# Gathered keys turned by pairs of groups, with the queries kept on lower and upper partitions

**Trace summary.** One profiled execution on the slowest core, in us unless ns is written; L12 is line 12 of the kernel. 1 busy time (PEld: TensorE's weight loads), 2 busy tenths in 40 slices (PEclk: granted clock), 3 DMA queues, 4 the chain that ended last, 5 costly groups with the idle time before them and its releaser, 6 DMA issues. The chain is left out here.

```text
span 1236.5 us, 26826 instructions
## 1 busy us (share of the span) xinstructions
PE 1117.2 (90%) x8622; PEld 900.2 (73%) x8622; DVE 1018.3 (82%) x2024; ACT 693.9 (56%) x1773; POOL 569.6 (46%) x953
## 2 busy tenths in 40 slices
PE   5999999999667789798998998989968999999998
PEld 4788888887355567587777776868756788888886
DVE  7799999999477787988887889874327899999998
ACT  5655555555435556656556665565756555555554
POOL 4233343342234646766557677477734233332331
PEclk9999999999756889899999999999977999999999
DMA  2567667765021111110111111011001667677764
GB/s 55 118 143 161 146 140 157 153 144 117 27 47 38 38 38 38 37 39 5 38 39 38 36 40 38 5 39 39 4 10 27 142 141 160 143 144 157 153 141 97
DMA packets 87482, 101.12 MB, mean 82 GB/s; under 512 B 57760, under 2 KB 71264, under 8 KB 79456
## 3 DMA queue, kind: packets, MB, share of 16 engines
q1 hardware_dynamic: 86336, 99.41, 36.3%
q10 hardware_dynamic: 1056, 0.52, 0.2%
HBM read 97.40 MB, written 2.51 MB: 81 GB/s over the span
## 5 line engine op out<-in xcount | busy, mean ns | idle before, releaser
L355 ACT ACTIVATE silu_f<-bank 128x512 f32<-128x512 f32 x264 | 158.2, 599 | 246.3 <-PE bank L528 246.1
L245 POOL CAST whi_f<-raw_f 128x256 fp32r<-128x256 f32 (+1 forms) x132 | 77.6, 588 | 356.1 <-issue 266.7
L526 PE MATMUL bank<-xhi_f,whi_f 128*128 128x512 f32 x528 | 209.9, 398 | 5.8 <-DVE act_f L446 4.4
L528 PE MATMUL bank<-xhi_f,wlo_f 128*128 128x512 f32 x528 | 209.5, 397 | 0.0
L527 PE MATMUL bank<-xlo_f,whi_f 128*128 128x512 f32 x528 | 208.4, 395 | 0.0
L466 DVE TENSOR_TENSOR alo_f<-act_f,ahi_f 128x512 fp32r<-128x512 f32 x264 | 197.9, 750 | 0.4
L461 DVE TENSOR_TENSOR act_f<-gated_f,mask_f 128x512 f32<-128x512 f32 x256 | 182.8, 714 | 17.6 <-DVE gated_f L449 5.9
L449 DVE TENSOR_TENSOR gated_f<-silu_f,bank 128x512 f32<-128x512 f32 x256 | 174.6, 682 | 13.9 <-PE bank L528 10.7
L364 ACT ACTIVATE ahi_f<-act_f 128x512 fp32r<-128x512 f32 x264 | 165.0, 625 | 10.1 <-DVE act_f L446 5.9
L1170 DVE TENSOR_SCALAR hot<-idxb,keyno 128x1024 f16<-128x1024 f16 x256 | 154.1, 645 | 0.0
L925 POOL TENSOR_TENSOR P<-P,small 128x416 f32<-128x416 f32 (+1 forms) x64 | 57.0, 891 | 184.7 <-DVE small L1194 182.4
(11 more groups left out here) (187 smaller groups left out, 2054.0 us busy)
## 6 DMA issues: line engine op xcount, KB each, us to landing
mask_f<-mask_dram_f SPq DMA_DIRECT2D x124, 512.0 KB, 5.8
idxb<-idx_dram SPq DMA_DIRECT2D x60, 256.0 KB, 3.6
raw_f<-n_ffn_expert_gate_k_dram SPq DMA_DIRECT2D x64, 64.0 KB, 5.8
raw_f<-in_ffn_expert_up_k_dram SPq DMA_DIRECT2D x64, 64.0 KB, 5.5
raw_f<-n_ffn_expert_down_k_dram SPq DMA_DIRECT2D x64, 64.0 KB, 5.2
cwin<-cpad SPq DMA_DIRECT2D x80, 16.0 KB, 1.8
mask_dram_f<-weightT_f SPq DMA_DIRECT2D x4, 256.0 KB, 3.1
out_dram<-xs SPq DMA_DIRECT2D x4, 256.0 KB, 2.7
```

The costliest lines, as they stand in the source:

```text
L355: act_e.activation(silu[m % 2][:, :], gate_ps[m % 2][:, :], ACT.Silu).then_inc(silu_done, 1)
L526: pe.matmul(out, whi[slot][:, i, :], hi, start=first, stop=False)
L528: return pe.matmul(out, wlo[slot][:, i, :], hi, start=False, stop=last)
```

**Old kernel.**

| what | value |
|---|---|
| time, median of 3 | 1237.81 us |
| the profiled execution: time, span | 1238.3 us, 1236.5 us |
| busy in the span | PE 90%, PEld 73%, DVE 82%, ACT 56%, POOL 46% |
| busy from 310 to 900 us, the attention (590 us) | PE 507.0, DVE 441.9, ACT 341.9, POOL 355.6 us |
| busy from 860 to 900 us (40 us) | PE 36.0, DVE 11.2, ACT 26.8, POOL 30.7 us |
| ScalarE's activation of 128x512 from PSUM (L355) | 599 ns |
| from 400 to 880 us, DVE L1138 waited for ACT L964 (relu) | 16.1 us |

**Task.**

```python
c_kv = x @ W_dkv                                  # width 32
I = einsum(relu(q_i . k_i), idx_w)                # indexer's scores
I = where(local, inf, I); I = where(causal, -inf, I)
_, idx = top_k(I, 96)
key_c = (c_kv @ W_uk)[idx]; value = (c_kv @ W_uv)[idx]
key_r = pope((x @ W_kr)[idx], angles_of_rank)     # width 32
scores = (q_c . key_c + q_r . key_r) * scale
out = softmax(scores) @ value @ W_out
```

**Patch.** Two neighbouring groups of 128 keys, 64 numbers each, are turned together into a block of 128x128: the even group's numbers land on partitions 0 to 63, the odd group's on 64 to 127. `GT` becomes 128 partitions by half the columns, and a chunk takes one bank of the ring and one copy. Products of odd groups read queries from partitions 64 to 127 of a new tile `QT_odd`, which two more copies per tile fill.

```diff
@@ plan
             for tile, chunk in turned(i, p):
-                a_tasks += [("GT", tile, 2 * chunk + g) for g in range(2)]
+                a_tasks.append(("GT", tile, chunk))
@@ tiles
-        GT = sb("GT", [64, GROUPS * 128], F32)
+        GT = sb("GT", [128, GROUPS // 2 * 128], F32)
+        QT_odd = sb("QT_odd", [128, 128, HEADS], F32)
@@ scalar
                             key = ("QT", n, h)
+                            act.wait_ge(a_filled, A_AT[key] + 1)
+                            act.activation(QT_odd[64:128, :, 4 * h:4 * h + 4],
+                                           ring(key)[0:64, :].rearrange("c (h t) -> c t h", h=4), ACT.Copy)
                             empty(key, QT[:, :, 4 * h:4 * h + 4],
                                   ring(key)[0:96, :].rearrange("c (h t) -> c t h", h=4))
...
-                        for q in (2 * chunk, 2 * chunk + 1):
-
-                            empty(("GT", tile, q), GT[:, q * 512:(q + 1) * 512], ring(("GT", tile, q))[0:64, :])
+                        empty(("GT", tile, chunk), GT[:, chunk * 512:(chunk + 1) * 512], ring(("GT", tile, chunk))[:, :])
@@ tensor, scores
-                o = ra(("S", i, p), ("GT", i, 2 * p + 1) if p >= 2 else ("QT", i, 1))
+                o = ra(("S", i, p), ("GT", i, p) if p >= 2 else ("QT", i, 1))
...
                         for g in range(4):
-                            at = (4 * blk_no + g) * 128
+                            at = (2 * blk_no + g // 2) * 128
+                            rows = slice(64 * (g % 2), 64 * (g % 2) + 64)
                             last = pe.matmul(o[32 * g:32 * g + 32, k * w + WIN:(k + 1) * w],
-                                             q[0:64, 32 * g:32 * g + 32], GT[:, at:at + 128],
+                                             (q_odd if g % 2 else q)[rows, 32 * g:32 * g + 32], GT[rows, at:at + 128],
                                              start=False, stop=True)
@@ tensor, gathered_turned
-                for g in range(2):
-                    o = ra(("GT", n, 2 * p + g))
-                    for k in range(4):
-                        last = pe.transpose(o[0:64, 128 * k:128 * k + 128], G[n % 2][:, 8 * p + 4 * g + k, :], ident)
-                    last.then_inc(a_filled, 1)
+                o = ra(("GT", n, p))
+                for k in range(4):
+                    pair = G[n % 2][:, 8 * p + 2 * k:8 * p + 2 * k + 2, :].rearrange("p g d -> p (g d)")
+                    last = pe.transpose(o[:, 128 * k:128 * k + 128], pair, ident)
+                last.then_inc(a_filled, 1)
```

More of the change, by code:

```diff
@@ L1293, in scores @@
                 b, tile = place(i)
-                o = ra(("S", i, p), ("GT", i, 2 * p + 1) if p >= 2 else ("QT", i, 1))
+                o = ra(("S", i, p), ("GT", i, p) if p >= 2 else ("QT", i, 1))
                 for k in range(2):
                     blk_no = 2 * p + k
-                    q = QT[:, blk_no * BLK:(blk_no + 1) * BLK, :].rearrange("c t h -> c (t h)")
+                    q, q_odd = (s[:, blk_no * BLK:(blk_no + 1) * BLK, :].rearrange("c t h -> c (t h)")
+                                for s in (QT, QT_odd))
                     if far:
```

**Predicted.** The prediction took VectorE, packed through most of a tile and idle mainly at tile boundaries, as the bound. 15 us added less 16 less 5 made it about 6 us faster, 1232 us, range 1213 to 1252 us.

**After the run.** Slower: a run takes 2.2% more time than it did.

The kernel after takes 1264.88 us (median of four runs, 1263.61 to 1266.49), the kernel before 1237.62 us beside it: a ratio of 1.0223, with a 95% interval of 1.0199 to 1.0246. It is about 27 us slower. The profiled execution has a span of 1264.7 us.

A forecast was written before the change was run, and what follows sets the result against it.

The forecast's parts named there:

- the query copies lie on the path at the boundary: Boundary between tiles: query copies fill 704.11 to 705.17, next scores begin at 705.22, VectorE idles 2.29 us before its reduction.
- a key copy costs the same in either width: ScalarE's key copies: 64x512 costs 587 ns, 128x512 about the same; halving them over 60 chunks frees some 35 us.
- the halved turning saves TensorE about 30 us: Key transposes on TensorE: four instead of eight per chunk should save 0.5 us a chunk, 30 us in all.
- products from the upper partitions take no longer: Score products of odd groups on TensorE: reading the upper partitions should cost as before.
- the way to the other side: Packed VectorE gains nothing from freed engines, boundaries keep 15 us: 1253 us; slower by over 0.3% had chance 0.30.
- the boundary price: Two odd-query copies per tile delay the next scores by 1.16 us; for 13 tiles, 15 us.
- the freed engines were to return 21 us: Fewer transposes and key copies shorten VectorE's smaller waits by 16 us and the last tiles by 5 us.
- VectorE's smaller waits: Within tiles: 27.6 us for gathered keys and 16.1 us in score additions waiting for ScalarE; 16 us counted as saved.
- the last tiles: End of the attention part, VectorE nearly idle and TensorE not: 5 us more saved.
- the copies were priced at 1.16 us a tile for 13 tiles: Odd-query copies, 581 ns each, ahead of the old ones at boundaries: 15 us added; the last three tiles may hide it.

**Why the prediction was wrong.**

I forecast 1232 us, in a range of 1213 to 1252, and a kernel 6 us faster; it came out 27 us slower, at 1264.88 us.

**Main cause.** Two ScalarE copies per tile were added in the stretch that TensorE and VectorE wait for at each boundary between tiles. Added alone to the kernel before, they gave 1268.49 us, a ratio of 1.0242 (1.021 to 1.0273), which is the whole loss. The same kind of copy, placed in the middle of the tile, gave 1242.38 us, a ratio of 1.0042. Over the whole span VectorE's wait for scores grew from 64.8 to 84.0 us, and its wait for gathered keys from 32.8 to 45.6 us; its busy time stayed.

**What was right.** That the query copies lie on the path at the boundary; that a key copy costs the same in either width (593 against 587 ns) and the halved turning saves TensorE about 30 us (67.9 us fell to 39.4); that products from the upper partitions take no longer (299 against 298 ns). Even the way to the other side was named: nothing gained, the boundary price whole. I gave that way 15 us, 1253 us in all, and the end lay 12 us beyond it.

**First failed step: the freed engines were to return 21 us.** I counted 16 us from VectorE's smaller waits, for gathered keys and in its score additions, and 5 us in the last tiles. The kernel with the halved turning and copying, but with the odd queries copied for the first tile only, had a ratio of 1.0 (0.9983 to 1.0017) to the kernel before. In its trace, from 400 to 900 us, VectorE waited 34.8 us for the gathered keys, against 32.8 us before, and 12.0 us for ScalarE in its score additions, against 16.1: together 2 us less, where I had counted 16. From the reduction at the 13th boundary to that at the 16th it took 90.2 us, against 89.9 us before, where I had counted 5. At a boundary ScalarE copies the gathered keys only when TensorE has done the attention of the tile before, and TensorE does that behind the first scores and the gather, which follow the query copies. A wait is not a stock from which any saved work can draw; I had not followed what ends it. TensorE was busy for 90% of the span, but that did not make its work the limit. The Trainium skill, in "Perfetto Trace Analysis", section "Identifying the Most-Contended Engine", says that the matmul busy share is not a good measure of how close one is to the roofline. No run here measures that distance; what they show is that, at 90% busy, 240 matmuls fewer saved no time.

**Second failed step: the copies were priced at 1.16 us a tile for 13 tiles, 15 us.** The four copies take 2.41 us where two took 1.06, so 1.35 us a tile. Over 16 tiles that is 21.6 us, my estimate of the plain delay from one boundary; it is rather high, since at four boundaries of the kernel before the score products began 1.1 to 1.6 us behind the end of the copies, so that a part of the delay could hide there. Measured, the copies cost 30 us when added to the kernel before, and 25 us (28 by the ratios) between the change with and without them. What the forecast left out altogether is TensorE's clock. At the seventh boundary TensorE idled for 2.86 us and then, from 617.4 to 620.7 us, ran at 1.2 GHz, and a gather of 40 products took 3.47 us where it takes 2.41 us at 2.4 GHz. VectorE's wait for gathered keys, which stands behind this gather, took 2.77 us there, against 1.71 us before. Over the span half clock grew from 156 to 202 us. With 16 transposes per tile added to the changed kernel, most of them beside the copies, the time fell from 1264.88 to 1256.81 us and half clock to 173 us; that gather took 2.41 us again, and the wait for gathered keys over the span went back from 45.6 to 32.9 us, while the wait for scores stayed (84.0 and 86.5 us). So the clock acted through the wait that I had expected to shrink. As many transposes added to the kernel before, where TensorE waits only 5.3 us in all for the query copies, cost 18 us. The Trainium skill, "TensorE: Matmul & The Clock Gate", Part 1, says that the throttled state is the default and that activity releases it; the trace agrees as far as it goes, with 2.86 us of idle ahead of the slow gather.

**What stays open.** How the 27 us divide exactly between plain delay and clock. The extra work won back 8 us, and it may have had a price that hides more. The wait for gathered keys, which the extra work brought back to its old size, had grown by 12.8 us, and from the first score product to the reduction the boundaries took 3.5 us longer in all. From these numbers I estimate the clock's part at 8 to 16 us. The remainder is the plain delay in front of the scores. Whether the freed TensorE work would be worth something if the clock did not fall: with the copies left out and TensorE kept busy the kernel took 1245.81 us, but the extra work's own cost is in that number.

**What to carry to other kernels.**

Before pricing an addition by its engine's load, find out who waits for the stretch in which it stands: 1.2 us of copies per tile cost 30 us at a boundary and 5 us in mid-tile, on the same half-idle ScalarE. Count a saving only when you have followed a wait of the limiting engine back to the very work that is saved. And where a change gives TensorE less to do and a longer wait, price the matmuls behind the wait at half clock as well. Compare waits over the whole span or tile by tile, not in a stretch of fixed length: from 400 to 880 us VectorE's wait for scores seemed to rise by 1.5 us (47.1 to 48.6), over the span it rose by 19.

**What the hardware showed that I had not expected.**

Adding 256 transposes to the changed kernel made it 8 us faster; TensorE's mean granted clock rose from 0.921 to 0.932, and the slow stretch moved off the products that VectorE waits for. Two neighbouring copies of 96x512 out of PSUM took 1.06 us together, but with a copy to another tile put ahead of each, the four took 2.41 us, 0.60 us from start to start; a copy cost 0.07 us more than in the pair.
